# A routed feed-forward layer taken into the slots around it, in a two-layer decoder on one core

### Which function is being tuned?

```python
# layer 0: 16-head self attention, then 16-head cross attention (head size 8), each followed by a layer norm
x = _layernorm(x + L0_attn(x));  x = _layernorm(x + L0_xattn(x, ctx_1024))
# routed feed-forward: the tokens of each batch are ranked by x @ router_w; the best 15 of 128 go through
t = x[chosen]                              # 16 batches x 15 rows, held as 2 tiles of 8 batches x 16 rows
h = t + attention(rope(rmsnorm(t) @ wqkv)) @ wo
y = h + gelu(rmsnorm(h) @ w1) @ w2         # 512 hidden features
x = _layernorm(x + scatter(y * weight))    # added at the chosen rows
# layer 1: 16 heads of size 64 ("wide heads"), layer norm, 16-head cross attention, layer norm, recurrence
x = _layernorm(x + L1_attn(x)) * gamma + beta
...
```

### What does the change do?

The two blocks after layer 0 and layer 0 itself become one block. The routed layer is cut by tile: a class `RoutedLayer` holds for each engine the steps of one tile of 128 tokens (instructions of 128 columns where there were 256 for both tiles). Tile 0, the first eight batches, is gathered in slot N of the small-head stage and taken to its attention's projection in the drain slots N+1 to N+7. Its feed-forward part is interleaved with tile 1's gather, keys and values ahead of the wide-head slots. The rest of tile 1 is put into wide-head slots -1 to 8, in which batches 0 to 7 are already attended to; batches 8 to 15 are normalised in slots 6 and 8. The wide-head slots are unrolled, without the hardware loop, and read X directly instead of through the DMA into `xs`. TensorE also gets 60 products of 128 x 128 by 128 x 512 (bf16) into banks that nobody reads, `keep_busy`: 13 in the drain, 35 before the wide-head slots and 12 in slot -1. Other steps of the routed layer do the same arithmetic as before.

```diff
+def keep_busy(nc, sb, bank, products):
+    for _ in range(products):
+        nc.tensor.matmul(bank, sb["identb"][:], sb["causal"][:].rearrange("p h k -> p (h k)"), start=True, stop=True)
...
+                if routes and t == N:
+                    pe.wait_ge(chosen_ready, B // 2)
+                    layer.tensor(pe, 0, "gather")
+                    shifted_scores(i, 0)
...
+            if routes and t == N + 1:
+                layer.tensor(pe, 0, "mask")
+            if routes and t == N + 2:
+                layer.tensor(pe, 0, "keys", 0, 1)
+            if routes and t == N + 3:
+                layer.tensor(pe, 0, "keys", 2, 3)
+            if routes and t == N + 4:
+                layer.tensor(pe, 0, "values", 0, 1)
+            if routes and t == N + 5:
+                layer.tensor(pe, 0, "values", 2, 3)
+                layer.tensor(pe, 0, "biases")
+            if routes and t == N + 6:
+                layer.tensor(pe, 0, "attended")
+            if routes and t == N + 7:
+                layer.tensor(pe, 0, "projected")
+            if routed(t - 9):
...
+            if routes and t == N:
+                causal_mask(i, 1, T_ps, "causal_t", exp_ready)
+                shifted_scores(i, 1)
...
+            if routes and N + 2 <= t < N + 8:
+                keep_busy(nc, sb, banks[:, 2, :], (2, 0, 5, 1, 2, 3)[t - N - 2])
...
+            if routes and t == N:
+                layer.vector(dve, 0, "gather")
+            if routes and t == N + 1:
+                layer.vector(dve, 0, "rotate")
+            if routes and t == N + 2:
+                layer.vector(dve, 0, "keys", 0, 1)
+            if routes and t == N + 3:
+                layer.vector(dve, 0, "keys", 2, 3)
+                layer.vector(dve, 0, "shifted")
+            if routes and t == N + 4:
+                layer.vector(dve, 0, "sums")
+                layer.vector(dve, 0, "values", 0, 1)
+            if routes and t == N + 5:
+                layer.vector(dve, 0, "values", 2, 3)
+                layer.vector(dve, 0, "attended")
+            if routes and t == N + 7:
+                layer.vector(dve, 0, "first sum")
...
-def routed_ffn(nc, ps_all, sb, X, late_loaded):
...
+class RoutedLayer:
...
+    def banks(self, tile, late):
+        at = (5, 6) if tile == 0 else (7, 7) if late else (0, 1)
+        return self.ps_all[:, at[0], :], self.ps_all[:, at[1], :]
...
+    def late_bank_free(self, pe, slot):
+        if slot in (0, 1, 4, 5, 6):
+            done = {0: "x1", 1: "hidden_sb1", 4: "x2", 5: "y0", 6: "y1"}[slot]
+            pe.wait_ge(self.ev[1][done], self.nth[done])
...
+    def _(pe):
+        free = S_ps[:, 2, :]
+        keep_busy(nc, sb, free, 6)
+        layer.tensor(pe, 0, "normed")
+        layer.tensor(pe, 1, "gather")
+        layer.tensor(pe, 0, "hidden")
+        layer.tensor(pe, 1, "mask")
+        keep_busy(nc, sb, free, 12)
+        layer.tensor(pe, 1, "keys", 0, 1)
+        keep_busy(nc, sb, free, 4)
+        layer.tensor(pe, 0, "second")
+        layer.tensor(pe, 1, "keys", 2)
+        keep_busy(nc, sb, free, 4)
+        layer.tensor(pe, 0, "scatter", 0, 1)
+        layer.tensor(pe, 1, "keys", 3)
+        keep_busy(nc, sb, free, 9)
...
+            if i == -1:
+                layer.tensor(pe, 1, "values", 0, 1)
+            if has(n):
+                pe.wait_ge(xt_ready, n + 1)
+                project(sb["d_q"], n, q, 0, bank_a, q_done)
+            if i == 0:
+                layer.tensor(pe, 1, "projected")
+            if i == 1:
+                layer.tensor(pe, 1, "hidden")
...
+                    pe.wait_ge(v_ready, 2 * r + 2)
+                layer.late_bank_free(pe, i)
+                project(sb["d_k"], n, q, 0, bank_c, k_done)
...
+            if i == -1:
+                keep_busy(nc, sb, PT_ps[:, 0, :], 5)
+                layer.tensor(pe, 1, "attended")
+                keep_busy(nc, sb, PT_ps[:, 0, :], 7)
+            if i in (0, 3, 4, 5):
+                pe.wait_ge(v_ready, 2 * i + 2)
+            if i == 0:
+                layer.tensor(pe, 1, "normed")
+            if i == 3:
+                layer.tensor(pe, 1, "second")
+            if i == 4:
+                layer.tensor(pe, 1, "scatter", 0)
+            if i == 5:
+                layer.tensor(pe, 1, "scatter", 1)
...
+    @block.vector
+    def _(dve):
+        layer.vector(dve, 0, "normed")
+        layer.vector(dve, 1, "gather")
+        layer.vector(dve, 1, "rotate")
+        layer.vector(dve, 0, "gate")
+        layer.vector(dve, 1, "keys", 0)
+        layer.vector(dve, 0, "gated")
+        layer.vector(dve, 1, "keys", 1)
+        layer.vector(dve, 0, "second sum")
+        layer.vector(dve, 0, "spread")
+        layer.vector(dve, 1, "keys", 2)
+        layer.vector(dve, 0, "sum of 0")
+        layer.vector(dve, 0, "moments of 0")
+        layer.vector(dve, 0, "sum of 1")
+        layer.vector(dve, 0, "shift")
+        layer.vector(dve, 0, "moments of 1")
+        layer.vector(dve, 1, "keys", 3)
+        layer.vector(dve, 1, "shifted")
+        layer.vector(dve, 0, "normalise")
+        layer.vector(dve, 1, "sums")
+        layer.vector(dve, 1, "values", 0, 1, 2, 3)
...
+            if i == 0:
+                layer.vector(dve, 1, "first sum")
+            if i == 2:
+                layer.vector(dve, 1, "gate")
+            if i == 3:
+                layer.vector(dve, 1, "gated")
+            if i == 4:
+                layer.vector(dve, 1, "second sum")
+                layer.vector(dve, 1, "spread")
+            if i == 5:
+                layer.vector(dve, 1, "sum of 0")
+                layer.vector(dve, 1, "moments of 0")
+            if i == 6:
+                layer.vector(dve, 1, "sum of 1")
+                layer.vector(dve, 1, "shift")
+            if i == 7:
+                layer.vector(dve, 1, "moments of 1")
+            if i == 8:
+                layer.vector(dve, 1, "normalise")
...
-def slots(eng, slot, stages=1):
-    for i in range(-EDGE, EDGE):
-        slot(i, i % 2, i // 2, 0)
-    for stage in range(stages):
-        with eng.Fori(0, (B - 2 * EDGE) // 2) as j:
-            for p in range(2):
-                slot(j * 2 + (B * stage + EDGE + p), (EDGE + p) % 2, j + (B * stage + EDGE + p) // 2, stage)
-        for i in range(B * (stage + 1) - EDGE, B * (stage + 1) + EDGE):
-            slot(i, i % 2, i // 2, stage)
-def one(t, i):
...
-            def slot(i, p, half, stage):
-                b = i + LEAD
-                if has(b):
-                    after(sp, xt_done, b - 1)
-                    sp.dma_start(xs[:, p, :], one(X, b)).then_inc(x_loaded[p], 16)
...
-        small_head_attention(nc, "layer0", banks, sb, X, [self0, cross0], later_loads=later_loads, late_loaded=late_loaded)
-        routed_ffn(nc, banks, sb, X, late_loaded)
-        wide_head_attention(nc, ps, sb, X, xs, late_loaded)
+        layer = RoutedLayer(nc, ctx, banks, sb, X)
         own = sb["QW"][:].rearrange("p u h k -> p (u h) k")
-        small_head_attention(nc, "layer1", banks, sb, X, [cross1], own)
+        with ExitStack() as early, nc.Block() as block:
+            small_head_attention(nc, block, early, "layer0", banks, sb, X, [self0, cross0], later_loads=later_loads,
+                                 late_loaded=late_loaded, layer=layer)
+            wide_head_attention(nc, block, early, ps, sb, X, layer)
+        with ExitStack() as later, nc.Block() as block:
+            small_head_attention(nc, block, later, "layer1", banks, sb, X, [cross1], own)
         recurrence_output(nc, banks[:, 0, :], sb, X, own, out)
```

More of the change, by code:

```diff
@@ L29 @@
 LEAD, LAG = 2, 2
-EDGE = 3
 LATE_LOADS = 7
@@ new lines, in sem @@
+    def sem(what):
+        return ctx.enter_context(nc.semaphore(f"{name}_{what}"))
+    xt_done, xt_ready, qk_done, k_ready = sem("xt_done"), sem("xt_ready"), sem("qk_done"), sem("k_ready")
+    if any("rope" in w for w in stages):
+        rope_prod, rope_sum = sem("rope_prod"), sem("rope_sum")
+    if any("key_mask" in w for w in stages):
+        keys_masked = sem("keys_masked")
+    high_ready, rest_ready, middle_ready, low_ready = (
+        sem("high_ready"), sem("rest_ready"), sem("middle_ready"), sem("low_ready"))
@@ new lines, in small_head_attention, with has, routed, ranked @@
+    slots_of = range(-8, N + (8 if routes else 7))
+    def has(b):
+        return 0 <= b < N
+    def routed(b):
+        return routes and N - B <= b < N
+    def ranked(t):
+        return sum(min(max(t - 6 - (N - B) + 1 - k, 0), B) for k in range(3))
+    @block.sync
+    def _(sp):
+        def stack(b, terms):
+            for t in terms:
+                q_part, k_part = TERMS[t]
+                sp.dma_start(terms_of[b // 2 % 3][t:128:HD, :, :, :],
+                             parts[:, b // 2 % 2, q_part:3 + k_part + 1:3 + k_part - q_part, :])\
+                    .then_inc(stacked[b // 2 % 3], 16)
+        def slot(t):
+            b = t + 2
+            if has(b) and t % 2 == 0:
+                sp.wait_ge(low_ready, b // 2 + 1)
```

(297 more changed lines are left out.)

1886 lines of the change are left out of this document (837 added, 1049 removed), and 7 rows, old and new, of the table vector.

### What does the profiler show before the change?

The page is one execution under the profiler, slowest core; times in us unless marked ns, Lnnn a source line. Parts: engine busy times, 40 slices in busy tenths (PEclk is TensorE's granted clock), DMA queues, the critical chain, the costliest instruction groups (busy, mean ns, idle before and its releaser), DMA issues. The chain is left out here.

```text
span 723.0 us, 19000 instructions
## 1 busy us (share of the span) xinstructions
PE 576.0 (80%) x7226; PEld 462.7 (64%) x7246; DVE 494.0 (68%) x1168; ACT 386.1 (53%) x806; POOL 293.5 (41%) x497
## 2 busy tenths in 40 slices
PE   1689889999997582647999999999995588998750
PEld 1467677777665471436878888888874366777640
DVE  5458887778885377547676777777773367887427
ACT  1478766556653020135766666667562456766523
POOL 1315566545433231012454454555554334453215
PEclk9999999999999596769999999999998569999985
DMA  4356654232110000000000000000000322211001
GB/s 133 96 160 176 177 142 94 50 82 54 46 39 2 1 0 0 0 12 8 5 5 8 4 4 7 4 4 4 1 1 1 87 52 69 67 46 40 1 1 59
DMA packets 43515, 31.50 MB, mean 44 GB/s; under 512 B 2992, under 2 KB 41648, under 8 KB 42800
## 3 DMA queue, kind: packets, MB, share of 16 engines
q1 hardware_dynamic: 43008, 30.18, 16.0%
q10 hardware_dynamic: 432, 0.29, 0.2%
HBM read 9.49 MB, written 1.05 MB: 15 GB/s over the span
## 5 line engine op out<-in xcount | busy, mean ns | idle before, releaser
L732 DVE TENSOR_REDUCE mx<-banks 128x8 f32<-128x1024 f32 x96 | 117.4, 1223 | 64.7 <-PE banks L419 64.4
L1558 POOL TENSOR_TENSOR P<-P,rinv 128x1024 f32<-128x1024 f32 x32 | 60.7, 1897 | 87.5 <-DVE rinv L1507 87.5
L1370 PE MATMUL banks<-xT,loaded_last 128*128 128x128 f32 x512 | 68.7, 286 | 0.4 <-ACT xT L1482 0.4
L1370 PEld LDWEIGHTS banks<-xT,loaded_last 128*128 128x128 f32 x512 | 63.4, 199 | 2.5 <-ACT xT L1482 0.7
L613 ACT ACTIVATE P<-banks 128x1024 f32<-128x1024 f32 x48 | 49.5, 1031 | 24.1 <-PE banks L437 24.0
L613 ACT ACTIVATE PT<-banks 128x1024 f32<-128x1024 f32 x48 | 49.3, 1028 | 23.7 <-PE banks L437 23.4
L838 POOL TENSOR_TENSOR ve<-mv,eps 128x1 f32<-128x1 f32 x48 | 9.2, 191 | 122.4 <-DVE mv L785 122.4
L1447 ACT ACTIVATE QW<-banks,d_qbs,d_qs 128x128 f32<-128x128 f32 x128 | 48.1, 460 | 18.2 <-PE banks L1370 18.2
L437 PE MATMUL banks<-big,minus 64*128 64x128 bf16 x768 | 56.4, 224 | 0.0
L1503 DVE TENSOR_REDUCE rsum<-P 128x8 f32<-128x1024 f32 x32 | 39.0, 1220 | 21.9 <-ACT P L1434 21.9
L1439 ACT ACTIVATE PT<-banks 128x1024 f32<-128x1024 f32 x32 | 32.8, 1025 | 37.0 <-PE banks L1351 37.0
(11 more groups left out here) (318 smaller groups left out, 1574.7 us busy)
## 6 DMA issues: line engine op xcount, KB each, us to landing
KW<-big SPq DMA_DIRECT2D x102, 128.0 KB, 2.6
VW<-big SPq DMA_DIRECT2D x42, 128.0 KB, 2.6
loaded_last<-in_last_dram SPq DMA_DIRECT2D x2, 768.0 KB, 5.0
loaded_late<-in_late_dram SPq DMA_DIRECT2D x1, 1026.0 KB, 5.5
loaded_late<-in_late_dram SPq DMA_DIRECT2D x1, 1025.5 KB, 5.7
ctx<-in_ctxT_dram SPq DMA_DIRECT2D x1, 1024.0 KB, 5.0
QW<-in_repeat_dram SPq DMA_DIRECT2D x1, 1024.0 KB, 5.7
kmask<-in_mask_BxS_ik_dram SPq DMA_DIRECT2D x1, 1024.0 KB, 5.4
```

The costliest lines, as they stand in the source:

```text
L732: nc.vector.tensor_reduce(sb["mx16"][:, :, 4 * g:4 * g + 4], S_ps.rearrange("p j (e k) -> p j e k", k=S), op=ALU.max, axis=AX.X).then_inc( ...
L1370: last = nc.tensor.matmul(bank[:, e * S:(e + 1) * S], weight[:, pair * 128:(pair + 1) * 128], sb["xT"][:, q, :], start=True, stop=True)
L1558: nc.gpsimd.tensor_tensor(sb["P"][:, u, :, :], sb["P"][:, u, :, :], bc(sb["rinv"][:, u, :], 2, S), ALU.mult).then_inc(p_ready, 1)
```

### How fast was the old version?

| | |
|---|---|
| median of 3 runs | 724.78 us (722.57 to 724.79) |
| profiled execution | 724.82 us, span 723.0 us |
| mean granted TensorE clock | 0.92 |
| TensorE matmul, busy | 576.0 us (80%), 7226 instructions |
| VectorE, busy | 494.0 us (68%) |
| ScalarE, busy | 386.1 us (53%) |
| GpSimd, busy | 293.5 us (41%) |

### What was expected?

With two chains interleaved, VectorE was taken to bound the head, and TensorE the wide-head slots. 33 us won in the head less 8 us given back made 25 us net, stated as 698 us, between 684 and 711 us.

### Faster or slower?

Change in run time: -4.1%.

The changed kernel takes 695.66 us, the median of four runs (693.8 to 698.75), where the kernel before took 724.78 us. That is 29.1 us won. The ratio of the means is 0.9585, with a 95% interval of 0.9508 to 0.9662; it counts a fourth run of the kernel before, which took 732.18 us. The forecast was 698 us, between 684 and 711.

A forecast was written before the change was run, and what follows sets the result against it.

The forecast's parts named there:

- That the head is won: From 228 us to the first wide-head subtraction: it comes near 294 in place of 327.57 us, 33 us won.
- 13 us for waits: In the head, 13 us allowed for waits that interleaving the two chains doesn't cover, beside 47 us of VectorE work.
- the filling of the wide slots: Before the first wide-head subtraction: 10 us of filling partly hides under tile 1's values, and 6 us stay.
- VectorE's extra work: In the head, cutting instructions by tile adds 5 us to VectorE's 55; about 13 us move into wide slots.
- What the wide slots give back: In the wide-head slots, tile 1's tail costs about 6 us of TensorE work and perhaps 2 us of waits.
- Worth little where VectorE limits: Unused products, mostly placed where TensorE waits, should keep the clock up but gain little; they were charged nothing.
- The stages after: The stages after the changed stretch were claimed to stay unchanged.
- the forecast's 25 us: Whole kernel: net gain of 33 us won in the head less 8 us given back.
- The way to the other side: Wide slots -1 to 8 stall TensorE about 3 us each, drain slots lose 5 us: 728 us; slower given 0.04.

### Why was the prediction right, and which terms were mis-sized?

**The main cause is overlap.** The routed layer's two tiles, run beside the drain of the small-head stage and in the wide-head slots, fill time in which engines stood waiting for each other. With all of it taken out of those slots again, and nothing else changed, the kernel took 741.62 us in place of 695.66: 46.0 us. Without the unused products in either kernel the difference is 36.8 us. Some of it may come through TensorE's clock, whose mean in the head was 0.83 with the overlap and 0.65 without; that share was not separated. One half alone is worth about the same as the other: with tile 0 put behind the drain 718.45 us, with tile 1's tail put ahead of the wide slots 718.62 us. The gain over the kernel before is smaller, 29.1 us. With nothing beside an attention slot and no unused products the changed kernel took 739.51 us, 1.63% (about 12 us) above the kernel before, which took 727.18 us beside it: in this form, nearly one tile after the other, the layer is dearer. From there the overlap takes it to 702.72 us, and the unused products from there to 695.66 us.

**That the head is won was right, and nearly its size.** The forecast brought the first wide-head subtraction from 327.57 to 294 us; it came at 289.65. It came this near by luck, by two errors that cancel in part. VectorE's work in the head was put at 47 us and measured 51.9 (the forecast started from 55 us up to 318 us; up to the first subtraction it was 57.6). Idle time was put at 13 us for waits and 6 us for the filling of the wide slots; VectorE's whole idle time there measured 61.65 - 51.92 = 9.7 us.

**VectorE's extra work was mis-sized.** The forecast charged 5 us for halving the instructions. From 228 us to the last subtraction VectorE works 215.1 us before and 228.0 us after: 12.9 us more. Nearly all of that, 12.1 us, is not the halving but nine instructions, or groups of the same instruction, that lasted longer beside one of GpSimd (last section). The forecast had no term for it. Likewise it moved 13 us of VectorE's work into the wide slots; there it grew by 176.04 - 157.48 = 18.6 us, of which 9.9 us is such lengthening.

**What the wide slots give back was right in kind.** The forecast was 6 us of TensorE work on the path and 2 us of waits; measured in slots 0 to 8 were 6.0 and 4.3 us, and 0.5 us more in the slots after. How much of the waits comes from the instructions that GpSimd lengthened was not tested.

**"Worth little where VectorE limits" was the step that failed.** The forecast gave the unused products no price and no worth. Without them the kernel took 702.72 us, 7.1 us more, with VectorE's work in the head unchanged and the mean granted clock 0.83 in place of 1.00. A busy share of 84% for VectorE doesn't make TensorE free: the chain goes back and forth between them, and each group of 16 products that lasts 3.3 us in place of 2.05 holds VectorE up. This agrees with the Trainium skill, "TensorE: Matmul & The Clock Gate", section "What's actually happening", by which "the default state is throttled, and activity releases the throttle".

**The stages after were forecast unchanged.** They took 2.7 us less in the profiled run (184.8 to 182.1 us), where the other five kernels took 183.4 to 184.7 us. Why is open; without it the forecast's 25 us would have stood against some 27. The misses in the head (4.9 us more won) and in the slots (2.7 us more given back) cancel in part. The forecast's own sum was off too: 724.78 - 25 is 699.8 us, not 698, and no term stands for the difference, which by luck lies toward the result. The sum for its way to a slower kernel has a last 3 us that nothing explains.

**The way to the other side did not come.** It had TensorE stall 3 us in each of ten wide slots. Slots 0 to 8 together got 4.3 us of standing, about 0.5 us each, where the steps of tile 1 were spread over the slots. It also had the inserted blocks lengthen the drain by 5 us. The drain did get longer: VectorE makes the last batch's selection at 255.00 us in place of 247.45. But the time is used, as VectorE works 11.23 of the 12 us from 240.

**Still open.** The worth of the ends of blocks alone was not measured. The profile of the kernel before bounds it: the last gather of the drain ends at 248.5 us and the routed block's first product starts at 249.18; the last write of X ends at 315.16 us and the first product of the wide slots starts at 317.70, behind the small DMA. Together these are 3.3 us.

### What carries over to other kernels?

Here a stage in which each engine waits for the one before it cost its latency, not its work: 90 us in which VectorE, the busiest engine, worked 55. In a pipelined kernel such a stage can be put beside the drain before it and the slots after it. Even a dearer form, halved instructions and two passes, can win: here, without the unused products, it took 12 us more than the kernel before when it stood alone, and 37 us less than that when set beside other work. Where a chain goes through TensorE and TensorE has idle time, products that nobody reads can pay by the clock alone, but look at the granted clock with and without them: they paid 7 us where TensorE had other work around them and nothing where the chain stood alone.

### What did the hardware show that was not expected?

Some of VectorE's instructions on SBUF lasted until a GpSimd instruction that was under way had ended. In the changed kernel, the timeline of GpSimd and then of VectorE:

```profile
256.92 1.90 POOL L1144 TENSOR_TENSOR big<-X,factor 128x1024 f32<-128x1024 f32 x1
...
256.99 1.91 DVE L1279 TENSOR_SCALAR attended<-x,rms 128x128 f32<-128x128 f32 x1 [0.67 <-POOL rms L1152]
...
301.06 0.24 DVE L1279 TENSOR_SCALAR attended<-x,rms 128x128 f32<-128x128 f32 x1
...
380.83 1.90 POOL L1714 TENSOR_TENSOR P<-P,rinv 128x1024 f32<-128x1024 f32 x1 [2.16 <-DVE rinv L1632]
...
381.24 1.51 DVE L1329 SCALAR_TENSOR_TENSOR nshift<-mv,ln 128x4 f32<-128x4 f32 x1
```

The first instruction took 1.91 us when it began just behind GpSimd's, and 0.24 us when it began ahead of one. The last, over four columns, took 1.51 us; the same step took 0.15 us in the kernel with tile 1's tail ahead of the wide slots, where GpSimd stood. The wide slots of the changed kernel hold seven such places, all beside GpSimd's multiplication of P, which takes 1.90 us. They took 14.4 us together, and the same instructions took 4.5 us in the kernel with the tail ahead: 9.9 us more. With 1.7 us for the step above at 256.99 and 0.5 us for a selection in the drain (0.80 us in place of 0.28) they make 12.1 of VectorE's extra 12.9 us. Not every instruction is held: VectorE's BATCH_NORM_AGGREGATE at 396.18 us took 0.38 us for four inside GpSimd's 395.44 to 397.34, and 0.38 us where GpSimd stood.

The Trainium skill, "SBUF — State Buffer", section "SBUF: two separate sides", says that GpSimd and some VectorE instructions take a shared pair of ports as an exclusive lock, and that whoever comes second waits for the whole instruction. The trace agrees: 256.99 + 1.91 is 258.90 us, and GpSimd's instruction ended at 258.82; 381.24 + 1.51 is 382.75, and GpSimd's ended at 382.73. What the kernel would gain with these steps moved away from GpSimd's was not tried.
